# Row maxima turned by VectorE and sent by four DMAs, with the weight folds moved into the first loop

### What is the reference?

```python
def _mha(qx, kx, wq, bq, wk, bk, wv, bv, wo, bo, mask, bias):
    q = (qx @ wq + bq).reshape(Bq, Lq, H, DH).transpose(0, 2, 1, 3)
    k = (kx @ wk + bk).reshape(Bq, Lk, H, DH).transpose(0, 2, 1, 3)
    v = (kx @ wv + bv).reshape(Bq, Lk, H, DH).transpose(0, 2, 1, 3)
    s = jnp.einsum('bhqd,bhkd->bhqk', q, k) / jnp.sqrt(jnp.asarray(DH, qx.dtype))
    ...
    a = jax.nn.softmax(s, axis=-1)
    o = jnp.einsum('bhqk,bhkd->bhqd', a, v).transpose(0, 2, 1, 3).reshape(Bq, Lq, D)
    return o @ wo + bo
```

```python
        q = x @ sa_q_W.T + sa_q_b
        k = x @ sa_k_W.T + sa_k_b
        v = x @ sa_v_W.T + sa_v_b
        sa = _mha(q, k, v, m_Wq, m_bq, m_Wk, m_bk, m_Wv, m_bv, m_Wo, m_bo, causal=True)
```

### Which lines change?

VectorE now writes the maxima of a group into one block of 32 columns (`max_column`), and `transpose` turns this 128 x 32 tile in blocks of 32 x 32 into `max_rows`. ScalarE then issues four DMAs per group, one for each block of 32 partitions, and no eviction. TensorE has no part in it. `row_max` is cleared at the start by GpSimd. Also, the folds become a fifth stream of the first loop; their operands lie in `hid`, `w1s` and `w2s`, the initial loads come in another order with semaphores of their own, and nothing waits for all of them. The MERGE strings of all loops are new.

```diff
+BLK = 32
+def max_column(h, i):
+    return h // GRP * BLK + h % GRP * TT + i
...
+def fold_stages():
+    for n in range(len(FOLDS)):
+        for t in range(KT):
+            yield "fold", 0, n, t
+        for t in range(KT):
+            yield "fold_bias", 0, n, t
+    yield "first_weights", 0
+    yield "spread", 0, 0
+    for n in range(len(BIASES)):
+        yield "bias_row", 0, n
+        if n + 1 < len(BIASES):
+            yield "spread", 0, n + 1
...
-    return [steps, maxima, between, context]
+    return [steps, maxima, between, context] + ([list(fold_stages())] if not j else [])
...
-        row_max = [sb(f"row_max{s}", [P, TT, H], BF16) for s in range(SLOTS)]
+        row_max = [sb(f"row_max{s}", [P, NG * BLK], BF16) for s in range(SLOTS)]
-        max_rows = sb("max_rows", [GRP, 2, TOK], BF16)
+        max_rows = sb("max_rows", [P, NG, BLK], BF16)
...
sync:
-            sp.dma_start(fa, folds_a).then_inc(loaded, 16)
-            sp.dma_start(fb, folds_b).then_inc(loaded, 16)
...
-            load_weights(0)
-            sp.wait_ge(ready, 1)
+            sp.dma_start(col[:], cols).then_inc(cols_in, 16)
+            sp.dma_start(own_rows[:], head_rows).then_inc(cols_in, 16)
+            load_inputs(0)
+            load_squares(0)
+            sp.dma_start(tab[:], tables).then_inc(tabs_in, 16)
...
+            load_inputs(1)
+            sp.dma_start(flat_w1, folds_a[:, 0:fold_w * fold_row]).then_inc(folds_in, 16)
+            sp.dma_start(flat_w2[:, 0:(len(FOLDS) - fold_w) * fold_row], folds_a[:, fold_w * fold_row:]).then_inc(folds_in, 16)
+            sp.dma_start(flat_hid[:, 0:len(FOLDS) * fold_row], folds_b).then_inc(folds_in, 16)
+            sp.dma_start(row[:], rows).then_inc(row_in, 16)
+            load_context(0)
+            load_squares(1)
+            load_context(1)
...
+                elif kind == "first_weights":
+                    for a in range(2, 6):
+                        load_squares(a)
+                    sp.wait_ge(*mx_filled.past(("fold", len(FOLDS) - 1, KT - 1)))
+                    load_weights(0)
...
tensor:
-            pe.wait_ge(loaded, 16 * N_LOADS)
...
-            pe.wait_ge(ready, 1)
+                if kind == "fold":
+                    n, t = stage[2:]
+                    if n == 0 and t == 0:
+                        pe.wait_ge(folds_in, 3 * 16)
+                    bank = held["fold", n, t] = mx_bank()
...
-                elif kind == "max_rows":
-                    a, g = stage[2:]
-                    pe.wait_ge(*mx_drained.past(("max", b, a, g * GRP + GRP - 1, TT - 1)))
-                    pair = held["row", b, a, g] = st_pair()
-                    for i in range(TT):
-                        mm = pe.matmul(pair[0:GRP, 0, i * P:(i + 1) * P], row_max[s][:, i, g * GRP:(g + 1) * GRP],
-                                       tb("eye"), start=True, stop=True)
-                    mm.then_inc(*st_filled.mark(("row", b, a, g)))
...
-                        pe.wait_ge(max_row_in[g], 16 * (j + 1))
+                        pe.wait_ge(max_row_in[g], P // BLK * 16 * (j + 1))
...
scalar:
-                    act.wait_ge(*st_filled.past(("row", b, a, g)))
-                    act.activation(max_rows[:, g % 2], held["row", b, a, g][0:GRP, 0], ACT.Identity) \
-                        .then_inc(*st_drained.mark(("row", b, a, g)))
-                    act.wait_ge(*st_drained.past(("row", b, a, g)))
-                    act.dma_start(packed["q"][MAXROW:MAXROW + 1, g * GRP:(g + 1) * GRP], max_rows[:, g % 2]) \
-                        .then_inc(max_row_in[g], 16)
+                    act.wait_ge(*row_step.past(("max_rows", b, a, g)))
+                    by_block = packed["q"][MAXROW:MAXROW + 1, g * GRP:(g + 1) * GRP] \
+                        .rearrange("o h (i k c) -> o k (h i) c", i=TT, c=BLK)
+                    for k in range(P // BLK):
+                        act.dma_start(by_block[:, k], max_rows[k * BLK:k * BLK + GRP * TT, g]).then_inc(max_row_in[g], 16)
...
vector:
+                elif kind == "max_rows":
+                    a, g = stage[2:]
+                    j = LOOP_NO[b, a]
+                    if j:
+                        dve.wait_ge(max_row_in[g], P // BLK * 16 * j)
+                    dve.wait_ge(*mx_drained.past(("max", b, a, g * GRP + GRP - 1, TT - 1)))
+                    dve.transpose(max_rows[:, g], row_max[s][:, g * BLK:(g + 1) * BLK]) \
+                        .then_inc(*row_step.mark(("max_rows", b, a, g)))
```

More of the change, by code:

```diff
@@ L76 @@
 FOLDS = [f"{m}{a}" for a in (2, 3) for m in ("q", "k", "v")]
+FOLDED = (2, 3)
+BIASES = [(f"bv{a}", f"o{a}", f"bo{a}") for a in (0, 1, 2, 3, 5)]
 COLS = ([(f"bv{a}", KT) for a in range(6)]
@@ L241 @@
-    "40": "002211101211101021222122011201101022111012330333233111121122330321101012212121021020121232200220"
-           "020223322220011010011211010110010210010100122222222020222022022202002022202002200022220202220222"
-           "00",
[L244 to L253, removed]
+    "first": "244014414110101114111101441101111010141110101111000111411101101104101101101101110010222222222244"
+           "244424244422424444422204042042400222204042220002422240220202200242000",
@@ new lines @@
+    "01": "011110111011111011011221110132101100112121113002011121011011212213112201102101110110120022222202"
+           "20220220200222020220020222022020220022220200222",
+    "10": "010103001101113022110121111010110121211102122110110002201011001011102113221110101101010110100011"
+           "012000222222202020222022022220202200202202220022002022202022000",
+    "11": "011011022111012110122122220201010221110110021110112111121111211112100020000202112122200201120110"
+           "21101102100012222220222000220202202200002222000220222002202202202022202022200",
@@ new lines @@
+    "20": "011110101121210121111011221122122020121211001102101110000121111121211120020221222200201200111000"
+           "0111001210102222222222222202022202202202220020220222220220202202022000",
+    "21": "011300121211121301101211222220201211101101111010110111000110111201101021101011010110110001112222"
+           "2232220200202202022202022022200020222202202022020220002",
+    "30": "010110221110103211021301112022122211322111101101101001112110100111100121001010101011010011010001"
+           "101222222220220022020202220200220220002202220022002022202022000",
@@ new lines @@
+    "31": "011011022111012110122122220201010221123310333233111211112111123311131112101221212221102023201022"
+           "220002202010012000211103211113020000022222222202022200202022202002220200022022202202002202022000"
+           "0",
+    "40": "011011022111012110122122220201010221123310333233111211112111123311131112101221212221102023220102"
+           "222000220201001220010110321111302000002222222220202220020202220200222020002202220220200220202200"
+           "00",
+    "41": "011011022111010100121111100111201101101011011000110100111120101211121112111211101001220202222203"
+           "33322200002220002020202220000222200202202220002020222202020200",
@@ new lines @@
+    "50": "011011022111010100121111100111201101101011011000110100111120101211121112111211101001222202022222"
+           "0333322200002220002020202220000222200202202220002020222202020200",
+    "51": "011011022111010100121111100111210101212131001110100101101110011001010110100110100011010011133333"
+           "3333333003330033303003330330003330333003330032330033023002222230",
+    "00": "003022110112111101211211101011122121110110111100201111101101123012000101110020111011011103333233"
+           "333330303333033330333300033333033033030033333000",
@@ L254 @@
+    "last": "011011022111010100121111100111210111010101110100011011100112101010201011001101000110100110100000"
+           "00222000020000220002000",
 }
@@ L330, in program @@
         o = sb("o", [P, TT, D])
-        ones = o[:, 0, 0:P]
         y = sb("y", [P, TT, D])
@@ L342, in program @@
         x_next = [hid[:, s * KT:(s + 1) * KT] for s in range(SLOTS)]
+        flat_hid, flat_w1, flat_w2 = (t[:].rearrange("p k n -> p (k n)") for t in (hid, w1s, w2s))
+        fold_row = KT * D
+        fold_w = FF // D
+        ones = flat_hid[:, len(FOLDS) * fold_row:len(FOLDS) * fold_row + P]
+        bias_at = [[flat_hid[:, len(FOLDS) * fold_row + (1 + n * KT + k) * P:len(FOLDS) * fold_row + (2 + n * KT + k) * P]
+                    for k in range(KT)] for n in range(2)]
         rec = sb("rec", [P, TT, GRP])
@@ L386, in program @@
         held = {}
[L388 to L392, removed]
+        cols_in = sem("cols_in")
+        tabs_in = sem("tabs_in")
+        row_in = sem("row_in")
+        sq_in = [sem(f"sq{a}_in") for a in range(6)]
+        folds_in = sem("folds_in")
         pool_ready = sem("pool_ready")
@@ L411, in program, with fold_a, fold_b @@
         pool_step = signal("pool_step")
[L413 to L419, removed]
+        def fold_a(n):
+            return (flat_w1 if n < fold_w else flat_w2)[:, n % fold_w * fold_row:(n % fold_w + 1) * fold_row] \
```

(122 more changed lines are left out.)

### Where does the old version spend its time?

The page is one execution under the profiler, slowest core; times in us unless marked ns, Lnnn a source line. Parts: engine busy times, 40 slices in busy tenths (PEclk is TensorE's granted clock), DMA queues, the critical chain, the costliest instruction groups (busy, mean ns, idle before and its releaser), DMA issues.

```text
span 3738.4 us, 56881 instructions
## 1 busy us (share of the span) xinstructions
PE 3608.7 (97%) x20560; PEld 1824.9 (49%) x20852; DVE 2373.9 (64%) x6039; ACT 2099.5 (56%) x2671; POOL 1139.4 (30%) x1051
## 2 busy tenths in 40 slices
PE   5999999999999999999999999999999999999998
PEld 3645645544564554544455555454446455455343
DVE  2775585655686577665577557667557855766556
ACT  0565565555655556565655555656564655655555
POOL 2432232222442233222253223222235323312232
PEclk8999999999999999999999999999999999999999
DMA  5311221122231231121232122112233212112111
GB/s 206 115 59 52 83 94 42 61 63 94 79 108 43 69 108 60 44 77 54 93 101 82 51 76 90 52 43 77 63 99 106 94 52 83 63 41 74 46 63 49
DMA packets 259255, 280.85 MB, mean 75 GB/s; under 512 B 24978, under 2 KB 251154, under 8 KB 255378
## 3 DMA queue, kind: packets, MB, share of 16 engines
q1 hardware_dynamic: 257444, 276.41, 22.5%
q10 hardware_dynamic: 1536, 0.79, 0.1%
HBM read 196.63 MB, written 79.69 MB: 74 GB/s over the span
## 4 chain that ended last, share of the span: by engine, by line
PE 87%; DVE 7%; ACT 2%; issue 1%; DMA 1%; POOL 1%; SPq 0%; ACTq 0%; DVEq 0%; POOLq 0%; another core or an unknown queue 0%
PE pv L667 15%; PE st L642 14%; PE mx L613 13%; PE mx L730 9%; PE mx L590 9%; PE st L694 9%; PE st L599 4%; PE mx L704 4%; DVE row_max L876 3%; PE mx L676 2%; PE mx L727 2%; PE st L740 1%; ACT probs L790 1%; DVE mx L879 1%; PE st L621 1%
## 5 line engine op out<-in xcount | busy, mean ns | idle before, releaser
L790 ACT ACTIVATE probs<-st 128x1024 f32<-128x1024 f32 (+1 forms) x1344 | 1262.7, 976 | 573.2 <-PE st L642 416.8
L876 DVE TENSOR_REDUCE row_max<-mx 128x1 bf16<-128x512 f32 x2048 | 1293.4, 685 | 384.5 <-PE mx L613 207.0
L956 POOL TENSOR_TENSOR qm<-q_high,own_rows 128x512 bf16<-128x512 bf16 x768 | 791.0, 1039 | 1752.8 <-PE mx L613 897.6
L613 PE MATMUL mx<-k_high,qm 128*128 128x512 bf16 (+3 forms) x2780 | 812.1, 341 | 32.2 <-DVE row_max L876 6.8
L642 PE MATMUL st<-q_packed,k_packed 97*128 97x512 bf16 (+2 forms) x3072 | 812.4, 343 | 10.3 <-ACT probs L790 1.9
L667 PE MATMUL pv<-probs,va 128*32 128x512 f32 (+2 forms) x6144 | 705.9, 531 | 7.6 <-DVE row_max L879 3.5
L613 PEld LDWEIGHTS mx<-k_high,qm 128*128 128x128 bf16 x3072 | 272.5, 97 | 524.9 <-issue 140.0
L879 DVE CUSTOM_DVE_ANT_0 mx<-mx,tab 128x192 f32<-128x192 f32 (+4 forms) x1024 | 400.1, 444 | 135.4 <-PE mx L613 130.3
L642 PEld LDWEIGHTS st<-q_packed,k_packed 97*128 97x128 bf16 (+1 forms) x3072 | 284.3, 98 | 349.9 <-ACT probs L790 89.6
L694 PE MATMUL st<-xT,w1s 128*128 128x512 f32 x768 | 340.6, 593 | 1.4 <-ACT probs L790 1.0
L901 DVE TENSOR_TENSOR y<-mx,row 128x256 f32<-128x256 f32 x224 | 93.8, 422 | 359.6 <-PE mx L730 353.2
(11 more groups left out here) (90 smaller groups left out, 3558.4 us busy)
## 6 DMA issues: line engine op xcount, KB each, us to landing
k_packed<-k_parts_dram SPq DMA_DIRECT2D x576, 128.0 KB, 2.7
q_packed<-q_parts_dram SPq DMA_DIRECT2D x576, 128.0 KB, 2.7
q_parts_dram<-q_low SPq DMA_DIRECT2D x96, 256.0 KB, 2.1
k_parts_dram<-k_low SPq DMA_DIRECT2D x96, 256.0 KB, 2.3
w1s<-w_dram SPq DMA_DIRECT2D x12, 1024.0 KB, 5.0
w2s<-w_dram SPq DMA_DIRECT2D x12, 1024.0 KB, 7.1
q_parts_dram<-q_high SPq DMA_DIRECT2D x48, 256.0 KB, 2.1
k_parts_dram<-k_high SPq DMA_DIRECT2D x48, 256.0 KB, 2.3
```

The source lines that it names most:

```text
L613: mm = pe.matmul(bank[:, 0:k1 - k0], qm[:, h % RING, i * P:(i + 1) * P], high["k"][s][:, t, k0:k1], start=True, stop=True)
L790: act.activation(dst[:, :, 0:w], held["scores", b, a, n, e][:, :, 0:w], ACT.Exp, scale=ATT_SCALE[a]) \
L876: ins = dve.tensor_reduce(top, scores, AX_X, ALU.max, negate=True)
L956: pool.tensor_tensor(qm[:, h % RING], high["q"][s][:, h // HT], own_rows[:, h % HT:h % HT + 1].to_broadcast([P, TOK]), ALU.mult) \
```

### How long did it take before?

| | |
|---|---|
| time, median of 3 | 3742.45 us (3741.68 to 3742.6) |
| profiled execution, time / span | 3740.43 / 3738.4 us |
| busy: TensorE, VectorE, ScalarE, GpSimd | 3608.7 (97%), 2373.9 (64%), 2099.5 (56%), 1139.4 us (30%) |
| chain that ended last | PE 87%, DVE 7%, ACT 2%, issue 1%, DMA 1% |
| granted TensorE clock | 0.995 mean, 0.8 in the first of 40 slices |
| TensorE busy in the first of 40 slices | five tenths; nine tenths in nearly all others |

### What happened to the run time?

The kernel now needs 1.7% less time.

The changed kernel takes 3679.54 us (3677.75 to 3682.81, 4 runs) against 3742.24 us (4 runs beside it): ratio 0.9833, 95% interval 0.9817 to 0.9849, 62.7 us less. Its profiled execution took 3678.36 us, with a span of 3676.6 us.

What follows compares the result with a forecast made beforehand. The prediction took TensorE to bound the kernel (97% busy, 87% of the chain of waits). It summed 3742 - 40 (start) - 50 (matmuls) + 30 (issues) to about 3682 us, range 3635 to 3730.

Steps and rivals of the forecast that it cites:

- The start: Before and in the first loop: first projection near 10 us, 59 us earlier, of which 40 us is kept.
- the scores at 33 us at the earliest: First loop: first parts of q and k queue an estimated 25 us, so scores cannot start before about 33 us.
- its 9.5: Initial loads: some 9.5 MB ahead of the first parts of q and k, an estimated 25 us.
- The matmuls: Loops: 768 transposing matmuls leave TensorE's queue, 58 us in sets of four, of which 50 us is taken.
- The issues: Loops, ScalarE's queue: four issues replace eviction and one issue, 1.2 us more per group; 30 us charged.
- the forecast's one eighth: Loops: of 224 us more in ScalarE's queue, one eighth is charged as reaching TensorE, 30 us.
- the forecast's strongest case for slower: Loops: half or more of 224 us reaches TensorE, start keeps only 20 us: 3784 us; slower had chance 0.09.

### Why was the prediction right, and what it left out?

The forecast was 3682 us in a range of 3635 to 3730, and the kernel takes 3679.5 us. Its sum was: 40 us saved at the start, 50 us of transposing matmuls taken from TensorE, and 30 us lost to four DMA issues in ScalarE's queue instead of one. The total is right to 2.5 us, and in part by luck: the start gave 7 us less than forecast and the loops 9 us more.

**The start: 40 us forecast, 33 us measured.** With the new loads and the folds in the first loop, and nothing else changed in the other loops, the kernel took 3708.25 us, 33.3 us less than before. The first projection starts at 8.13 us instead of 69.00; the forecast had about 10. It had the scores at 33 us at the earliest, since the first parts of q and k queue behind the loads that the first projection does not need. By the array sizes these are 8.2 MB and not its 9.5, yet the parts reached DRAM at 33.8 and 34.4 us, close to its bound. What it left out is their way back: twelve loads into the packed operands, issued one after another from 34.42 us, so that scores start at 44.26. From there the folds share TensorE with the loop, and 55 us of head start at the first scores is 35.6 us at the end of the first loop.

**The matmuls: 50 us forecast, about 76 us in the new orders.** With three of the four issues left out, the changed kernel took 3632.04 us, 76.2 us below the kernel that has the new start alone. So removing matmuls and eviction, in orders made for it, was worth more than the time in which the matmuls held TensorE (0.3 us a group, 58 us). That run has new orders too, so the 76 us are not the matmuls by themselves. Where orders and start stayed the old ones and the maxima went out by four DMAs, turning them by VectorE instead of matmuls and eviction was worth 99.5 us (3921.75 to 3822.27 us).

**The issues: 30 us forecast, 47.5 us measured.** The mechanism was right: four issues take 2.4 us of ScalarE's queue in one lump, exp falls behind, and TensorE waits for it. With one DMA of the four the kernel was 47.5 us faster, and TensorE's waits for exp before scores and values fell from 29.3 to 2.5 us. Three issues of 0.61 us and the 0.03 us gaps for 192 groups are 369 us of ScalarE's queue, of which 13% reached TensorE. That is near the forecast's one eighth, but on another base: it took the eighth of 224 us (223 by its own rows), from which the eviction that goes was already taken off, and 47.5 us is 21% of those. So the two terms are not the same as the two measured ones; only their sum compares, 20 us forecast against 28.7 us.

**What the prediction left out: the orders of the stages**, which the diff changes too, as new MERGE strings. It charged a share of ScalarE's time as if that share belonged to the route of the maxima. It belongs to route and order together. With the new start throughout, the new route (VectorE's transpose, four DMAs) with the old orders took 3782.91 us, 74.7 us slower than the old route with them, and 103.4 us slower than with the new. In the kernel before, three more DMA issues a group, with nothing taken out, cost 180.3 us, about half of their 334 us in ScalarE's queue (three issues of 0.58 us, 192 groups). So the forecast's strongest case for slower, half of the issue time reaching TensorE, was true in the old orders with the eviction kept. In the new orders it did not come about, and why is shown in part. The groups whose scores follow with no score stage behind the sending of their maxima fell from 20 of 192 to 1, and TensorE's waits for those DMAs from 23.6 us to 0.2 us; its waits for VectorE's row maxima fell from 27.1 to 4.9 us and those for exp from 44.1 to 30.3. These are some 60 of the 103.4 us. Against them the changed kernel waits 16.2 us for the parts of q to come back from DRAM, next to nothing with the old orders; with one DMA of the four that wait is still 13.6 us, so most of it does not come from the issues. The forecast had no term for it.

**The main cause of the measured 62.7 us**: 33.3 us is the start. The other 28.7 us is route and orders as one change (the parts add up to 62.0, as the kernel before took 3741.57 us beside the run with the start alone). Neither half gives the 28.7 us: the route alone makes the loops 74.7 us slower, the orders alone 168 us slower (3876.22 us, where TensorE stood before the transposing matmuls, waiting for VectorE's last reduction, 90.1 and 48.4 us). Together they take the matmuls and the eviction out, about 76 us, and pay 47.5 us of it back for three issues.

By the Trainium skill, "DMA: Bandwidth & Descriptors", section "Issuing engines are not separate DMA queues", issuing from several engines saves only the sequencer's time to initiate, usually small beside the DMA. Here an issue is 0.61 us beside 1.8 us from issue to landing, and on an engine that TensorE depends on, three of them a group cost 47.5 us in orders where TensorE hardly waits for the landing (0.2 us); the measurement decides.

What stays open: whether the same four DMAs issued by another engine would give the 47.5 us back was not tried. Nor is it separated how the 76 us divide between the matmuls, the eviction, the freed score banks and the orders, or which of the fallen waits makes the rest of the 103.4 us.

### What carries over to other kernels?

In a kernel whose stages are interleaved by a fixed order, a new route and a new order are one change: judge the route with an order made for it, and never credit either alone. A DMA issue is invisible in busy time, so cost it from the queue's own rows, as a lump, and ask what the engine that issues would otherwise have drained. Sending a small row in four pieces for layout's sake can cost most of what the layout saves: here 47.5 of 76 us.

### What did the runs show of the hardware?

The clock of TensorE fell in the loops of the changed kernel where it does not with the start alone. Windows: length, busy us (count) of PE, PEld, DVE, ACT and POOL, granted clock, DMA share, GB/s. Then TensorE's timeline in the first window, and its waits of this kind in the whole kernel (us in total, times, longest).

```profile
1000.00:1010.00 10.00, 5.49 (x40) 4.17 (x41) 3.26 (x21) 2.13 (x4) 2.08 (x2) 0.66 0.63 199
1010.00:1014.00 4.00, 3.98 (x31) 2.52 (x29) 2.30 (x14) 1.30 (x2) 1.04 (x1) 1.00 0.38 104
...
1004.51 0.34 PE L679 MATMUL st<-q_packed,k_packed 106*128 106x192 bf16 x1 [4.62 <-DMA q_packed<-q_parts_dram]
...
PE st L679 <- DMA q_packed<-q_parts_dram: 16.2, 6, 4.9
```

TensorE stood for 4.62 us until 1004.51 us, waiting for a part of q. The granted clock was 1.00 from 1000 to 1002 us, 0.76 in the next two, and 0.50, the lower level of 1.2 GHz, from 1004 to 1008 us with TensorE at work again; from 1010 us it was 1.00. Summed over the loops behind the first, one minus the granted clock, times the length, is 13.7 us in the changed kernel, 29.0 us in the same with the old orders, and zero with the start alone. With one DMA of the four it is still 10.2 us. These are times at less clock, not a measured cost, as TensorE also waits in such stretches. The Trainium skill, "TensorE: Matmul & The Clock Gate", section "HAM oscillation — how this bites in real kernels", has a kernel whose waits for DMA between matmuls lower the clock; the fall behind this 4.62 us wait agrees.

An issue of a 1 KB DMA from 16 partitions took ScalarE 0.61 us (median; 0.51 us where it was the only one of its group), of a quarter row from 4 partitions 0.58 us, and of a whole row of 4 KB from 4 partitions 0.58 us: from 4 partitions the size made no difference, the number did.
